# One gather for three destination rows in setup, and five groups of the first layer gathered in setup into a ring held for the whole program

**Profile.** How to read it: one execution, slowest core, us unless ns; L and a number is a source line. 1 busy time by engine, 2 the same in 40 slices (tenths; PEclk the granted TensorE clock), 3 DMA queues, 4 the chain that set the end, 5 groups by cost and what they waited for, 6 DMA issues and landing times. The chain is left out here.

```text
span 3705.7 us, 94035 instructions
## 1 busy us (share of the span) xinstructions
PE 3064.9 (83%) x18787; PEld 2423.0 (65%) x18788; DVE 2577.6 (70%) x9547; ACT 2437.7 (66%) x7362; POOL 2462.7 (66%) x2287
## 2 busy tenths in 40 slices
PE   0999999949999994767664766758999999978997
PEld 0888888838888884766664666654444444438997
DVE  4688888843434333777774777766888888868888
ACT  0577777746666663877774777765666666646777
POOL 3766666436666635777756777748888888845665
PEclk9999999979999997888887888878999999989999
DMA  2344444334444435777754555542222222236775
GB/s 56 91 122 117 122 117 115 104 85 139 131 134 133 132 95 140 203 205 197 210 162 113 158 149 154 152 124 63 67 65 66 66 65 68 64 86 181 220 225 165
DMA packets 758592, 468.80 MB, mean 127 GB/s; under 512 B 70627, under 2 KB 726798, under 8 KB 758382
## 3 DMA queue, kind: packets, MB, share of 16 engines
q1 hardware_dynamic: 436526, 208.70, 20.5%
q0 software_dynamic: 63296, 129.40, 12.8%
q10 hardware_dynamic: 258560, 128.39, 12.0%
HBM read 311.03 MB, written 154.25 MB: 126 GB/s over the span
## 5 line engine op out<-in xcount | busy, mean ns | idle before, releaser
L466 PE MATMUL gcn_sums<-gcn_ring,gcn_sel 128*128 x3344 | 521.9, 299 | 237.2 <-DMA gcn_ring<-yz_t,gcn_idx 65.0
L1447 PE MATMUL msg_rel<-msg_relw,msg_xsT 128*128 128x512 f32 x1568 | 704.8, 601 | 4.8 <-DVE msg_odd L1547 4.4
L466 PEld LDWEIGHTS gcn_sums<-gcn_ring,gcn_sel 128*128 128x128 f32 x3344 | 467.5, 209 | 256.9 <-issue 253.5
L1492 ACT ACTIVATE msg_parts<-msg_rel,msg_coef 128x128 f32<-128x128 f32 x1568 | 446.9, 368 | 275.4 <-PE msg_rel L1447 275.4
L1447 PEld LDWEIGHTS msg_rel<-msg_relw,msg_xsT 128*128 128x128 f32 x1568 | 288.3, 190 | 345.0 <-issue 235.4
L404 POOL DMA_INDIRECT gin_ring<-in_x,gin_idx x352 | 390.2, 1109 | 184.7 <-PE gin_sums L470 97.1
L504 DVE TENSOR_TENSOR gcn_sel<-dst_win,gcn_line 128x1024 f32<-128x1024 f32 (+1 forms) x222 | 254.1, 1155 | 330.7 <-PE gcn_sums L466 330.6
L466 PE MATMUL appnp_sums<-appnp_ring,appnp_sel 128*128 x1672 | 305.2, 315 | 189.0 <-DMA appnp_ring<-y_t,appnp_idx 67.5
L404 POOL DMA_INDIRECT gcn_ring<-y_t,gcn_idx x352 | 332.0, 943 | 184.3 <-PE gcn_sums L466 94.4
L404 POOL DMA_INDIRECT msg_xs<-x_t,msg_sidx x352 | 370.4, 1052 | 93.7 <-issue 84.6
L404 POOL DMA_INDIRECT gcn_ring<-yz_t,gcn_idx x352 | 350.3, 995 | 107.3 <-issue 101.8
(11 more groups left out here) (232 smaller groups left out, 7704.9 us busy)
## 6 DMA issues: line engine op xcount, KB each, us to landing
y_t<-gin_yo ACTq DMA_DIRECT2D x98, 256.0 KB, 2.6
gcn_yin<-y_t SPq DMA_DIRECT2D x98, 256.0 KB, 2.8
yz_t<-gcn_yo ACTq DMA_DIRECT2D x98, 256.0 KB, 2.4
gcn_yin<-yz_t SPq DMA_DIRECT2D x98, 256.0 KB, 5.5
gcn_rin<-y_t SPq DMA_DIRECT2D x98, 256.0 KB, 5.5
y_t<-gcn_yo ACTq DMA_DIRECT2D x98, 256.0 KB
appnp_yin<-y_t SPq DMA_DIRECT2D x98, 256.0 KB, 4.5
x_t<-appnp_yo ACTq DMA_DIRECT2D x98, 256.0 KB
```

The lines of the kernel that those rows point to most:

```text
L466: ins = nc.tensor.matmul(sums[t], sel[:, i * G + t, :], rows[:, bass.ds(((where[t] + i) & last) * (D + 1), sums[t].shape[-1])], start=(i = ...
L1447: ins = nc.tensor.matmul(rel[t % 2][:, h * B // 2:(h + 1) * B // 2, :].rearrange("p b d -> p (b d)"), xsT[:, c, t * P:(t + 1) * P], relw[: ...
L1492: nc.scalar.activation(parts[c][:, i - DV, t, :], rel[t % 2][:, i, :], ACT.Copy, scale=coef[:, c, t, i:i + 1]).then_inc(scaled, 1)
```

**Old kernel.**

| what | value |
|---|---|
| median of 3 runs | 3711.07 us (3708.59 to 3711.24) |
| the profiled execution's own time | 3707.36 us |
| its span on the core | 3705.7 us |
| TensorE (PE) busy | 3064.9 us, 83% |
| GpSimd (POOL) busy | 2462.7 us, 66% |
| VectorE (DVE) busy | 2577.6 us, 70% |

**Reference program.**

```python
# src, dst: 50000 edges, sorted by dst
def layer0(h):                                   # GIN
    agg = segment_sum(h[src], dst, N)
    z = (1 + eps) * h + agg
    z = relu(z @ W1 + b1) @ W2 + b2
    return relu(layernorm_affine(z + h))
x = layernorm(x + layer0(x))
x = layernorm(x + gcn_gcn(x))      # two normalised segment sums
x = layernorm(x + appnp(x))        # one
x = layernorm(x + relational(x))   # messages of 50000 edges, one segment sum
```

**Patch.** Setup now stores the destination list a second time, in a form in which row k + 2 holds the edge tiles k, k + 1 and k + 2 side by side, so that one indirect DMA per column fetches all three rows of a window (4 in place of 12), with one list of row numbers in place of three. Between its own gathers GpSimd also gathers the source rows of the first five groups (20 tiles) of the first layer into a ring that is held for the whole program; the first layer begins its gathers with group 5. The first sums wait for a second count of `ring_ones`, which GpSimd gives once it has branched on `general`. The other layers use the same ring, and gather all of their groups themselves as before. On the slow path, not taken here, the first five groups are loaded over the gathered ones.

```diff
-        base = [16 * G, 16 * G * WIN] + [0] * (RING - 2)
+        base = [0] * RING
+        ring0 = hold("ring0", [P, RING * G, D + 1])
@@ setup, sync
                 sp.dma_start(dstp_t.rearrange("(c k) e -> k c e", k=NG), natf[0][:]).then_inc(dst_rows_out, 16)
+                for i in range(WIN):
+                    first = WIN - 1 - i
+                    sp.dma_start(dstw_t[first:first + NT, i * P:(i + 1) * P].rearrange("(c k) e -> k c e", k=NG),
+                                 natf[0][:]).then_inc(dst_ranges_out, 16)
+                for edge, n, i in ((0, 2, 0), (0, 1, 1), (NT + 1, 1, 1), (NT, 2, 2)):
+                    sp.dma_start(dstw_t[edge:edge + n, i * P:(i + 1) * P], natf[0][0:n, 0, :]).then_inc(dst_ranges_out, 16)
@@ setup, gpsimd
+                def early(first, n):
+                    for k in range(first, first + n):
+                        nc.gpsimd.indirect_dma_start(
+                            out=ring0[:, k, 0:D], out_offset=None, in_=x[:, :],
+                            in_offset=bass.IndirectOffsetOnAxis(ap=src_idx[:, k:k + 1], axis=0)
+                            ).then_inc(landed[k // G], 16)
+                pool.wait_ge(cols_ready, 1)
+                early(0, 5)
                 pool.wait_ge(dst_rows_out, 16)
                 pool.wait_ge(kh_ready, 1)
...
+                early(5, 4)
+                pool.wait_ge(dst_ranges_out, 16 * (WIN + 4))
                 pool.wait_ge(wk_ready, 1)
-                for c in range(G * WIN):
+                for c in range(G):
                     nc.gpsimd.indirect_dma_start(
-                        out=wrows[0:NG, c, :], out_offset=None, in_=dstp_t[:, :],
-                        in_offset=bass.IndirectOffsetOnAxis(ap=wki[0:NG, c:c + 1], axis=0),
-                        bounds_check=NT - 1, oob_is_err=False).then_inc(wrows_in, 16)
-                pool.wait_ge(wrows_in, 16 * G * WIN)
+                        out=wrows[0:NG, c * WIN:(c + 1) * WIN, :].rearrange("p i e -> p (i e)"), out_offset=None,
+                        in_=dstw_t[:, :], in_offset=bass.IndirectOffsetOnAxis(ap=wki[0:NG, c:c + 1], axis=0),
+                        bounds_check=NT + WIN - 2, oob_is_err=False).then_inc(wrows_in, 16)
+                early(9, EARLY * G - 9)
+                pool.wait_ge(wrows_in, 16 * G)
@@ setup, vector
-                for c in range(G):
-                    for i in range(WIN):
-                        then(nc.vector.tensor_scalar(wki[:, c * WIN + i:c * WIN + i + 1], k0[:, c:c + 1],
-                                                     float(i), None, ALU.add))
-                dve.sem_inc(wk_ready, 1)
-                then(nc.vector.tensor_scalar(woff[:], wki[:, 0:G * WIN:WIN], RING * G - 1, None, ALU.bitwise_and))
+                then(nc.vector.tensor_scalar(wki[:], k0[:], float(WIN - 1), None, ALU.add), wk_ready)
+                then(nc.vector.tensor_copy(own_w[:], k0[:]))
+                then(nc.vector.tensor_scalar(woff[:], own_w[:], RING * G - 1, None, ALU.bitwise_and))
@@ fill_ring (GpSimd, every layer that gathers)
             def gather(s, m, on):
-                if on(0):
+                if on(0) and not (isinstance(s, int) and s < early):
                     free(s, m, on)
                     idx_gather(pool, s, m, m, idx, tabs, idx_in, slots[m], turn)
...
             with pool.Else():
+                if early:
+                    pool.sem_inc(filled, 1)
                 sweep(gather, 0)(pool)
@@ first layer (the other layers take ring0 as their ring too)
-            ring = sb("ring", [P, RING * G, D + 1])
+            ring = ring0
-                fill_ring(pool, (ring, x), gathered, idx, idx_in, turn, free, W)
+                fill_ring(pool, (ring, x), gathered, idx, idx_in, turn, free, W, EARLY, ring_ones)
-                pe.wait_ge(ring_ones, 1)
+                pe.wait_ge(ring_ones, 2)
```

More of the change, by code:

```diff
@@ L18 @@
 HALF = UNROLL // 2
+EARLY = 5
 HEAD = 10
@@ L43, in build @@
     dstp_t = nc.dram_tensor("dst_rows", (NT, P), F32).ap()
+    dstw_t = nc.dram_tensor("dst_ranges", (NT + WIN - 1, WIN * P), F32).ap()
     def grouped(ap2, q, rows=P * G):
@@ L75, in build @@
         any_rows, any_now, any_put = (whole.enter_context(nc.semaphore(n)) for n in ("any_rows", "any_now", "any_put"))
-        base = [16 * G, 16 * G * WIN] + [0] * (RING - 2)
+        rows_in, wrows_in, any_load = (whole.enter_context(nc.semaphore(n)) for n in ("rows_in", "wrows_in", "any_load"))
+        base = [0] * RING
         def count_gathers(ring, first=0):
@@ L158, in build @@
             woff = sb("woff", [P, G], I32)
+            own_w = sb("own_w", [P, G], I32)
             third = sb("third", [P, 1], I32)
             own_i = sb("own_i", [1, NT], I32)
-            wki = sb("wki", [P, G * WIN], I32)
+            wki = sb("wki", [P, G], I32)
             wrows = sb("wrows", [P, G * WIN, P])
@@ L179, in build @@
             turned = sem("turned")
-            dst_rows_out = sem("dst_rows_out")
+            dst_rows_out, dst_ranges_out = sem("dst_rows_out"), sem("dst_ranges_out")
             pivots = sem("pivots")
@@ L183, in build @@
                                                                              "own_set"))
-            rows_in, wrows_in = landed[0], landed[1]
             wturned = sem("wturned")
@@ L319, in _ @@
                 then(nc.vector.tensor_scalar(k0[:], k0[:], klim[:, 0:1], klim[:, 1:2], ALU.max, ALU.min))
-                for c in range(G):
-                    for i in range(WIN):
-                        then(nc.vector.tensor_scalar(wki[:, c * WIN + i:c * WIN + i + 1], k0[:, c:c + 1],
-                                                     float(i), None, ALU.add))
-                dve.sem_inc(wk_ready, 1)
-                then(nc.vector.tensor_scalar(woff[:], wki[:, 0:G * WIN:WIN], RING * G - 1, None, ALU.bitwise_and))
-                dve.wait_ge(wrows_in, 16 * G * WIN)
+                then(nc.vector.tensor_scalar(wki[:], k0[:], float(WIN - 1), None, ALU.add), wk_ready)
+                then(nc.vector.tensor_copy(own_w[:], k0[:]))
+                then(nc.vector.tensor_scalar(woff[:], own_w[:], RING * G - 1, None, ALU.bitwise_and))
+                dve.wait_ge(wrows_in, 16 * G)
                 for c in range(G):
@@ L475, in window_sums, with fill_ring @@
                 products(WIN - 1)
-        def fill_ring(pool, tabs, slots, idx, idx_in, turn, free, width, beside=None, depth=0):
+        def fill_ring(pool, tabs, slots, idx, idx_in, turn, free, width, early=0, filled=None):
             def gather(s, m, on):
-                if beside is not None:
-                    beside(s, m, on)
-                if on(0):
+                if on(0) and not (isinstance(s, int) and s < early):
                     free(s, m, on)
@@ L495, in fill_ring @@
             with pool.If(pool.value_load(general[0:1, 0:1], min_val=0, max_val=1) > 0):
-                sweep(load, depth)(pool)
+                for q in range(early):
+                    pool.wait_ge(slots[q], base[q] + 16 * G)
+                    nc.gpsimd.dma_start(tabs[0][:, q * G:(q + 1) * G, 0:width],
+                                        grouped(agg_t, q)[:, :, 0:width]).then_inc(any_load, 16)
+                if early:
+                    pool.wait_ge(any_load, 16 * early)
+                    pool.sem_inc(filled, 1)
+                sweep(load, 0)(pool)
             with pool.Else():
-                sweep(gather, depth)(pool)
+                if early:
+                    pool.sem_inc(filled, 1)
+                sweep(gather, 0)(pool)
         def build_sel(dve, q, sel, done, line=iota_row):
```

**Effect.** Change in run time: -0.79%.

The changed kernel takes 3678.06 us (median of 4 runs, 3676.57 to 3681.45) where the kernel before takes 3709.83 us (4 runs, 3699.97 to 3711.24). The ratio is 0.9921 with a 95% interval of 0.9903 to 0.994: faster by 22 to 36 us.

The account below looks back on a forecast made before the run. The prediction took two serial waits ahead of the first sums as the cost, with TensorE pacing the layer behind them. About -12 us in setup and -14 us at the first layer's start gave 3711 - 26 = 3685 us, range 3675 to 3697.

Parts of the forecast that it names:

- Setup, predicted -12 us: Setup, before the first layer: eight gathers fewer take off 10.7 us, small operations 2.0 us, 1 us given back for landing.
- The early gathers, nine ahead of the window gathers and eleven behind them, hold nothing up in setup: GpSimd in setup: five fit before the pivots, four while VectorE counts; eleven take some 14 us beside equally long VectorE work.
- The first layer's start, predicted -14 us: First layer: sums stop waiting until 95.23 for two groups' gathered rows and start near 81 of the old clock.
- TensorE keeps the lead to the end: First layer onward: TensorE, busy 97.48 of 100 us, sets the pace, so the start's gain should stay to the end.
- The way to a slower kernel that was named: First layer: granted clock falls from 1.00 to 0.9 over some 400 us, costing 40 us, giving 3725 us; slower had chance 0.04.
- The sum: Whole program: setup's and the first layer's gains together take 26 us off 3711 us, giving 3685 us.

**Why the prediction was right, and where one of its steps was not.**

The cause of the result is that two waits, one behind the other and both ahead of the first sums, were cut, and that the layer behind them is paced by TensorE. Setup's wait for the window rows of the destination list fell from 17.93 to 7.54 us, and the first layer's wait for gathered rows went away; a shorter one, for the first rows of `x`, stands in its place. The first sums begin at 67.80 us in place of 95.23, and the program's last store comes 25.9 us sooner. Each half was also timed alone: with the one gather for three rows alone the kernel took 3697.68 us against 3710.81, with the early gathers alone 3693.08 against 3710.81. The two gains, 13.1 and 17.7 us, make 30.8 us; the whole change measured 31.8 us, 3678.06 against 3709.83.

- **Setup, predicted -12 us: right.** The layer's block began at 62.49 us in place of 74.58, 12.1 us sooner. The first window gather went out 2.2 us sooner (36.09 against 38.30), 2.05 of it for the small operations that fell away, and eight gathers fewer took 10.8 us. The landing behind the last of them took 2.1 us in place of 1.5, for three times the bytes per row; 1 us had been set aside for it.
- **The early gathers, nine ahead of the window gathers and eleven behind them, hold nothing up in setup: right.** The first fetch of destination rows began at 24.66 us, where it was 24.89 before, and the last early gather ended at 55.09 us, ahead of VectorE's last operation of setup, which ended at 57.67. With twelve window gathers kept it was as close: 68.0 against 70.0 us.
- **The first layer's start, predicted -14 us: the term measured 15.3 us, and the step behind it was wrong in two ways.** The prediction had the sums wait for two groups' gathers, and after the change for GpSimd's branch and then for TensorE's reading of its window offsets, an estimated 2 to 3 us. First, it is three groups: twelve gathers at 1.25 us each were out at 93.2 us in the kernel before, and the sums followed 2.0 us later. With only two groups gathered early the sums began at 75.86 us and the kernel took 3691.19 us; with three they began at 68.16 us and it took 3682.65 us. Five groups were more than enough, so the miscount did not spoil the sum; that was luck, since two groups would have been enough by the prediction's own count. Second, the new gate is the load of the first rows of `x`: with that load issued 1.25 us sooner, the sums began 1.13 us sooner. The term came out within 1.3 us by luck too: the load, issued at 64.12 us, held the sums until 67.80, about where the branch and the estimated reading of the offsets had put them.
- **TensorE keeps the lead to the end: right.** The first layer's sums take 649.5 us after (67.8 to 717.3) and 647.8 us before, and TensorE is busy 96.07 of 100 us between 200 and 300 us. What GpSimd gains beyond the first sums is slack, as predicted: three groups gave a ratio of 0.9928 to the kernel before, five gave 0.9921, and in that layer GpSimd now waits 114.1 us for TensorE's sums to free ring slots, where it waited 97.4.
- **The way to a slower kernel that was named, a granted clock of 0.9 in the first layer that costs 40 us, did not come in any size that counts:** the clock was 0.98 after and 1.00 before between 200 and 300 us, 1.00 in both over the layer's sums, and these took 1.7 us more.
- **The sum.** 3685 us was predicted, and the median is 3678.06, inside the range of 3675 to 3697. The traces hold 26.0 us of gain (spans of 3705.7 and 3679.7), just the predicted 26; that this fits to the last us is chance, as the first sums gained 27.4 us and 1.4 of it was lost again on the way to the end. The medians give 31.8 us. The 6 us between belong to no stage: the profiled execution before took 3707.36 us, 2.5 below its median, and the one after 3681.45, 3.4 above its own and the slowest of its four.

How a gather's row in the profile relates to its landing mattered here. The twelfth gather's row ended at 93.19 us, and what waited for it went on at 95.23. The Trainium skill says on its page "Perfetto Trace Analysis", section "DMA Instruction — SWDGE (GPSIMD)", that the profiled end of such an instruction is the end of writing its descriptors (the orders that the DMA engines carry out), not of moving the data. The 2.0 us agree.

**What to carry to other kernels.**

Look for work that a later stage needs first and an earlier stage has idle time for: here GpSimd's 20 early gathers fitted into time of setup in which it waited for VectorE or had nothing left to do, and cost nothing there. How much has to be moved is read from the first consumer's waits in the code, at the very step that issues it: one group short costs some 8 us here, two groups more give nothing that was measured. A gain at a serial start can reach the end when the stage behind it is paced by another engine: here 25.9 of 27.4 us did. The next gate may stand close behind the old one, and the trace names it: here the sums came to wait for the load of `x`.

**What the runs showed of the hardware.**

An indirect gather of 98 rows costs GpSimd the same for 1536 bytes a row as for 512: 1.03 us against 1.04 us; the landing took 0.5 us more. So joining three rows that lie side by side saved two thirds of the issue time, 10.8 us for eight gathers fewer.

Gathers land late beside a burst of plain loads on another queue. With two groups gathered early and the loads of `x` in flight (298 GB/s between 70 and 72 us), the sums went on 5.8 us after the row of the last gather that they needed had ended (70.07 to 75.86 us). In the kernel before, with the loads of `x` from group 2 on held back until eight gathers had landed, it was 5.2 us; without that burst it was 2.0 us. The Trainium skill, page "DMA: Bandwidth & Descriptors", section "Issuing engines are not separate DMA queues", says that transfers started by different engines run on the same 16 DMA engines and interleave. These landings agree.
